# q and k turned by DMA transposes instead of TensorE transposes, with the projections in one run

## The diff under test

The transposes of q and k leave TensorE's, ScalarE's and VectorE's programs. SP's queue has a DMA transpose of [128, 1024] bf16 for every 128 tokens instead, four for q and four for k in a tile, straight from the normed rows to QF or KF. The normed q is written to PT (the buffer of the probabilities), the normed k stays in TM. On TensorE v, q and k now follow each other without halves between them, and twelve halves follow k, where there were three, two, three and two. SP's queue has the four transposes of q ahead of the tile's first refills, and each of the first four refills is followed by one transpose of k.

```diff
-AFTER_Q, AFTER_QT, AFTER_K, AFTER_KT = 3, 2, 3, 2
+AFTER_K = 12
 # pe_program
-            def qk_transpose(kind, g):
-                for tc in range(TCN):
-                    t.wait_ge(nrm_done, nu_n(kind, g, 1, tc) + 1)
-                    take(tc)
...
                     if ci == 0 and qb == 0:
-                        t.wait_ge(kt_ev, kt_n("q", g, 3) + 1)
+                        for tc in range(TCN):
+                            t.wait_ge(qt_ld[tc], 16 * (g + 1))
+                            t.wait_ge(kt_ld[tc], 16 * (g + 1))
                     if kc == TCN:
-                        t.wait_ge(kt_ev, kt_n("k", g + 1, 3) + 1)
+                        t.wait_ge(kt_ld[0], 16 * (g + 2))
...
                 project("q", g, 0)
                 project("q", g, 1)
-                fill(AFTER_Q)
-                qk_transpose("q", g)
-                fill(AFTER_QT)
                 if g < LAST:
                     project("k", g + 1, 0)
                     project("k", g + 1, 1)
-                    fill(AFTER_K)
-                    qk_transpose("k", g + 1)
-                    fill(AFTER_KT)
+                fill(AFTER_K)
 # dve_program, norms and attend
+                        if kind == "q" and g > 0:
+                            v.wait_ge(av_done, 16 * g)
...
                         elif kind == "k":
-                            v.wait_ge(kt_done, kt_n("q", g - 1, tc) + 1)
...
+                            v.wait_ge(xt_done, 4 * g + tc + 1)
+                            v.wait_ge(kt_ld[tc], 16 * g)
...
-                            TM[:, o:o + 512].rearrange("p (h c) -> p h c", h=8),
+                            (PT if kind == "q" else TM)[:, o:o + 512].rearrange("p (h c) -> p h c", h=8),
...
                 if g < LAST:
-                    v.wait_ge(kt_done, kt_n("k", g + 1, qb) + 1)
+                    v.wait_ge(kt_ld[qb], 16 * (g + 2))
 # sp_program
+            def transpose_q(g):
+                if g > 0:
+                    s.wait_ge(qk_done, QK_END[g - 1])
+                for tc in range(TCN):
+                    s.wait_ge(nrm_done, nu_n("q", g, 1, tc) + 1)
+                    s.dma_start_transpose(QF[:, :].rearrange("p (ec t) -> p ec t", ec=DCN)
+                                          [:, :, 128 * tc:128 * tc + 128],
+                                          PT[:, 1024 * tc:1024 * tc + 1024]).then_inc(qt_ld[tc], 16)
+            def transpose_k(g, tc):
+                s.wait_ge(nrm_done, nu_n("k", g, 1, tc) + 1)
+                s.dma_start_transpose(KF[g % 2][:, :].rearrange("p (ec t) -> p ec t", ec=DCN)
+                                      [:, :, 128 * tc:128 * tc + 128],
+                                      TM[:, 1024 * tc:1024 * tc + 1024]).then_inc(kt_ld[tc], 16)
...
             store_wa("o", 1)
             store_wa("o", 0)
+            transpose_q(0)
             for j in range(8, HALVES):
                 store_gu(j)
+                if j in (8, 10, 12, 14):
+                    transpose_k(1, j // 2 - 4)
...
                 projected("q", g, 1)
                 load_wa("o", g, 0)
-                refill(AFTER_Q + AFTER_QT)
+                transpose_q(g)
                 if g < LAST:
                     projected("k", g + 1, 0)
                 load_wa("o", g, 1)
-                refill(AFTER_K + AFTER_KT)
+                if g < LAST:
+                    for tc in range(TCN):
+                        refill(1)
+                        transpose_k(g + 1, tc)
+                    refill(AFTER_K - 4)
+                else:
+                    refill(AFTER_K)
```

More of the change, by code:

```diff
@@ L70, in vu_n @@
     return 8 * g + 4 * eh + tc
-def kt_n(kind, g, tc):
-    return 4 + 8 * g + tc if kind == "q" else 8 * g + tc
 def wa_n(kind, g, eh):
@@ L212, in build_nc @@
         x00_ld = [mk(f"x00_ld{i}") for i in range(4)]
+        qt_ld = [mk(f"qt_ld{i}") for i in range(4)]
+        kt_ld = [mk(f"kt_ld{i}") for i in range(4)]
         out_st = mk("out_st")
-        xt_done, pj_done, kt_done = mk("xt_done"), mk("pj_done"), mk("kt_done")
+        xt_done, pj_done = mk("xt_done"), mk("pj_done")
         qk_done, av_done, at_done = mk("qk_done"), mk("av_done"), mk("at_done")
@@ L218, in build_nc @@
         dl_done = mk("dl_done")
-        ln_rt, xn_ev, sq_done, rt_done, kt_ev, v_ev = (mk("ln_rt"), mk("xn_ev"), mk("sq_done"),
-                                                       mk("rt_done"), mk("kt_ev"), mk("v_ev"))
+        ln_rt, xn_ev, sq_done, rt_done, v_ev = (mk("ln_rt"), mk("xn_ev"), mk("sq_done"),
+                                                mk("rt_done"), mk("v_ev"))
         ex_done, ao_ev, s_ev, th_done, yt_done = (mk("ex_done"), mk("ao_ev"), mk("s_ev"),
@@ L426, in pe_program @@
             project("k", 0, 1)
-            qk_transpose("k", 0)
             for g in range(NTILES):
@@ L501, in norms @@
                         a.activation(st(8 + r, 8), st(r, 8), AF.Sqrt).then_inc(rt_done, 1)
[L503 to L512, removed]
             def v_evict(g):
@@ L586, in act_program @@
             norms("k", 0)
-            qk_evict("k", 0)
             for g in range(NTILES):
@@ L602, in act_program @@
                 norms("q", g)
-                fill(AFTER_Q)
-                qk_evict("q", g)
-                fill(AFTER_QT)
                 if g < LAST:
                     norms("k", g + 1)
-                    fill(AFTER_K)
-                    qk_evict("k", g + 1)
-                    fill(AFTER_KT)
+                fill(AFTER_K)
                 for qb in range(TCN):
@@ L669, in norms @@
                         v.wait_ge(rc_done, u + 1)
-                        if kind == "k" and g == 0:
+                        if kind == "q" and g > 0:
+                            v.wait_ge(av_done, 16 * g)
+                        elif kind == "k" and g == 0:
                             v.wait_ge(xt_done, 4 + tc + 1)
                         elif kind == "k":
-                            v.wait_ge(kt_done, kt_n("q", g - 1, tc) + 1)
[L674 to L679, removed]
+                            v.wait_ge(xt_done, 4 * g + tc + 1)
+                            v.wait_ge(kt_ld[tc], 16 * g)
                         o = 1024 * tc + 512 * eh
                         v.scalar_tensor_tensor(
-                            TM[:, o:o + 512].rearrange("p (h c) -> p h c", h=8),
+                            (PT if kind == "q" else TM)[:, o:o + 512].rearrange("p (h c) -> p h c", h=8),
                             n8.unsqueeze(2).broadcast_to([128, 8, 64]), 1.0 / EPS_L2,
@@ L727, in attend @@
                 if g < LAST:
-                    v.wait_ge(kt_done, kt_n("k", g + 1, qb) + 1)
+                    v.wait_ge(kt_ld[qb], 16 * (g + 2))
                 else:
-                    v.wait_ge(kt_done, kt_n("q", g, qb) + 1)
+                    v.wait_ge(at_done, 4 * (g - 1) + qb + 1)
                 for par in range(2):
@@ L886, in sp_program @@
             load_x(2, XL, x0_ld)
+            for tc in range(TCN):
+                transpose_k(0, tc)
             s.dma_start(EB[:, :].rearrange("p (c n) -> p c n", c=2),
@@ L926, in sp_program @@
                 load_wa("o", g, 1)
-                refill(AFTER_K + AFTER_KT)
+                if g < LAST:
+                    for tc in range(TCN):
+                        refill(1)
[3 more added lines that the diff above has]
+                    refill(AFTER_K)
                 for j in range(4):
                     load_wd(g, j)
-                refill(HALVES - (AFTER_Q + AFTER_QT) - (AFTER_K + AFTER_KT) - 4)
+                refill(HALVES - AFTER_K - 4)
                 if g < LAST - 1:
```

## What the kernel has to compute

```python
xn = _layernorm(x)                                  # x: (32, 2048, 1024) float32
q, k = _l2norm(proj(xn, Wq)), _l2norm(proj(xn, Wk)) # 16 heads of 64
v = proj(xn, Wv)
attn = softmax(q @ k.T + alibi)                     # keys j with 0 <= j - i < 128 only
s = (attn @ v) @ Wo.T
gate, up = xn @ wg.T, xn @ wu.T                     # hidden 3072, int weights / 127
g = silu((silu(gate) * up) @ wd.T)
out = x + s * g
```

## The kernel as it stood

| | |
|---|---|
| time, median of 3 runs | 3244.93 us (3242.89 to 3481.7) |
| profiled execution, its time / its span | 3254.05 us / 3252.5 us |
| TensorE busy, granted clock | 3129.3 us (96%), 0.989 of full speed |
| VectorE, ScalarE, GpSimd busy | 49%, 37%, 4% |
| DMA queue q1 / q0, share of 16 engines | 43.5% / 13.9% |
| chain that ended last | TensorE 91%, DMA 7%, issue 1% |

### Profiler output for the unedited kernel

How to read it: one execution, slowest core, us unless ns; L and a number is a source line. 1 busy time by engine, 2 the same in 40 slices (tenths; PEclk the granted TensorE clock), 3 DMA queues, 4 the chain that set the end, 5 groups by cost and what they waited for, 6 DMA issues and landing times.

```text
span 3252.5 us, 57858 instructions; the slowest of 8 cores (3238.7 to 3252.5 us)
## 1 busy us (share of the span) xinstructions
PE 3129.3 (96%) x18964; PEld 1523.6 (47%) x19328; DVE 1578.4 (49%) x2887; ACT 1198.8 (37%) x2114; POOL 128.9 (4%) x228
## 2 busy tenths in 40 slices
PE   6877999999999999999999999999999999999998
PEld 3433444444444444444444444444444444444443
DVE  3541645546365453644536365454644536445353
ACT  3431433424344242433425344242433425334141
POOL 1110000000000000000000000000000000000000
PEclk9988999999999999999999999999999999999999
DMA  9999646465554645546455554645546455454453
GB/s 216 215 206 246 200 143 203 131 191 182 168 170 139 226 144 178 195 130 211 140 188 181 167 176 139 214 153 185 182 129 222 136 179 188 140 178 137 157 158 104
DMA packets 193774, 564.83 MB, mean 174 GB/s; under 512 B 21200, under 2 KB 21200, under 8 KB 176592
## 3 DMA queue, kind: packets, MB, share of 16 engines
q1 hardware_dynamic: 158672, 441.55, 43.5%
q0 software_dynamic: 34816, 119.55, 13.9%
HBM read 527.47 MB, written 60.82 MB: 181 GB/s over the span
## 4 chain that ended last, share of the span: by engine, by line
PE 91%; DMA 7%; issue 1%; DVE 0%; SPq 0%; ACT 0%; POOL 0%; DVEq 0%; POOLq 0%; ACTq 0%
PE psB L297 39%; PE psA L265 20%; PE psB L392 9%; PE psA L392 9%; PE psA L368 6%; PE psA L323 2%; DMA WGU<-wg 2%; PE psA L342 2%; PE psA L279 2%; DMA XE<-x 1%; DMA WD<-wd 1%; DMA WD<-wdT_s 1%; DMA wgT_s<-WGU 1%; PE psA L353 1%; DMA WA<-wq 1%
## 5 line engine op out<-in xcount | busy, mean ns | idle before, releaser
L297 PE MATMUL psB<-XN,WGU 128*128 128x512 bf16 x5908 | 1356.0, 380 | 36.0 <-DMA WGU<-wg 16.0
L297 PEld LDWEIGHTS psB<-XN,WGU 128*128 128x128 bf16 x6144 | 581.9, 98 | 690.9 <-issue 20.7
L265 PE MATMUL psA<-WA,XN 128*128 128x512 bf16 x2886 | 650.1, 383 | 35.1 <-DMA WA<-wq 10.1
L703 DVE SCALAR_TENSOR_TENSOR HID<-TH,psB 128x512 bf16<-128x512 f32 x384 | 264.1, 688 | 582.2 <-ACT TH L535 576.2
L265 PEld LDWEIGHTS psA<-WA,XN 128*128 128x128 bf16 x2944 | 288.2, 98 | 391.8 <-issue 57.4
L535 ACT ACTIVATE TH<-psB 128x512 f32<-128x512 f32 x384 | 232.2, 605 | 604.9 <-PE psB L297 604.6
L694 DVE TENSOR_TENSOR HID<-psB,HID 128x512 bf16<-128x512 f32 x384 | 264.6, 689 | 220.0 <-PE psB L297 205.7
L548 ACT ACTIVATE PT<-psA 128x512 bf16<-128x512 f32 x496 | 256.0, 603 | 94.2 <-PE psA L323 94.2
L392 PE MATMUL psA<-WD,HID 128*128 128x512 bf16 x990 | 226.8, 381 | 13.8 <-DMA WD<-wd 9.9
L494 ACT ACTIVATE SQ<-psA 128x512 f32<-128x512 f32 x256 | 152.2, 595 | 233.5 <-PE psA L265 208.3
L368 PE MATMUL psA<-WA,AOF 128*128 128x512 bf16 x1024 | 231.4, 379 | 0.2 <-issue 0.2
(11 more groups left out here) (68 smaller groups left out, 2017.5 us busy)
## 6 DMA issues: line engine op xcount, KB each, us to landing
WGU<-wgT_s SPq DMA_DIRECT2D x360, 256.0 KB, 2.7
WGU<-wuT_s SPq DMA_DIRECT2D x360, 256.0 KB, 2.7
WD<-wdT_s SPq DMA_DIRECT2D x90, 512.0 KB, 5.6
WA<-wdT_s SPq DMA_DIRECT2D x88, 512.0 KB, 5.2
out<-XE POOLq DMA_DIRECT2D x128, 256.0 KB, 3.9
WA<-wqT_s SPq DMA_DIRECT2D x30, 1024.0 KB, 5.9
XE<-x POOLq DMA_DIRECT2D x15, 2048.0 KB, 13.4
WA<-woT_s SPq DMA_DIRECT2D x30, 1024.0 KB, 5.1
```

Of the source, the lines that this page charges most:

```text
L265: i = t.matmul(bank(tc), XN[g % 2][:, 512 * dc + 128 * tc:512 * dc + 128 * tc + 128], w[:, 512 * dc:512 * dc + 512], start=(dc == 0), stop ...
L297: i = t.matmul(bank(b), w[:, 128 * dc:128 * dc + 128], XN[g % 2][:, 512 * dc:512 * dc + 512], start=(dc == 0), stop=(dc == DCN - 1))
L703: v.scalar_tensor_tensor(hid, TH[:, o:o + 512], 1.0, bank(4 + hc % 2), ALU.add, ALU.mult).then_inc(gt_done, 1)
```

## A guess before measuring

TensorE, busy for 96% of the span, was taken to bound the kernel: 3245 - 57 + 9 = 3197 us, a gain of 1.5%. The range was 3182 to 3360 us.

## Measured

Run time went down by 0.57%.

The changed kernel takes 0.9943 of the time of the kernel before, with a 95% interval of 0.9929 to 0.9957: a gain of 0.57%, or some 18.5 us of 3245 us. (The medians that were measured, 3295.36 us and 3350.53 us of 6 runs each, hold executions in which one die ran slower; the ratio leaves those out.) The profiled execution took 3223.37 us with a span of 3221.7 us.

The account below looks back on a forecast made before the run.

Parts of the forecast that it names:

- the term of 9 us for the first tile: First tile: TensorE waits for weights and buffers come free later behind twelve halves, so 9 us of the gain is lost.
- the 57 us: TensorE, 16 tiles: removing two groups of 32 transposes per tile, 1.78 us each, saves 57 us on the critical path.
- SP's queue holds out: SP's queue, each tile: eight transposes fit within about 35 us if each holds the queue for at most 3.6 us.
- The forecast of 3375 us: SP's queue: 5 us transposes make TensorE wait 11 us in each of 16 tiles, adding 180 us; over 2% slower: 0.28.

Follow-up runs that it names:

- a second set of runs: The changed kernel unaltered, run again on another chip against the kernel before on that chip: ratio 0.9942 (0.9922 to 0.9962).

## Review

### Why the prediction was wrong

The prediction was 3197 us, a gain of 1.5% made of 57 us taken off TensorE less 9 us lost in the first tile. Measured was a gain of 0.57%, 0.9929 to 0.9957 of the time before. The way was right and the range held it, but the gain was under half of what was forecast.

**The main cause: the first tile goes at the pace of the DMA engines, and the transposes gave them more to move.** In this tile (tile 0; the next is tile 1) the weights are read, cast and stored; the kernel before moved 71.27 MB by the start of tile 1 at 221 GB/s with the DMA engines' share at 1.00. The change moved 74.76 MB, also at 221 GB/s. Twelve transposes of 256 KB are 3.1 MB, and at that rate 14 us; by the 1.7 us of all 16 engines that one takes over the whole run, an estimate, it would be 20 us. Measured over the cores, tile 1 starts at 336.3 us (338.6 us in a second set of runs) instead of 319.6 us. Two experiments show it. With the twelve transposes of tile 0 alone back on TensorE, tile 1 starts at 319.3 us and the kernel takes 0.9866 of the time before, a gain of some 43 us in place of 18.5 us. With that kernel burdened with twelve plain copies of 256 KB that nothing waits for, it starts at 330.8 us and the kernel takes 0.9922. So the added bytes are most of the loss; 5 to 8 us of it are not accounted for by them.

**The step that failed** is the term of 9 us for the first tile, which measured 17 to 19 us at the start of tile 1 and some 25 us in the timed ratios (0.9943 against 0.9866). It counted that weight buffers come free later, as twelve gate/up halves now follow k in one run; that costs nothing that could be seen (319.3 us with this order and TensorE's transposes, 319.6 us before). It left out that the transposes themselves need the DMA engines, and counted them only as time on SP's queue. The profile before had the row for it: the DMA share is 9 in each of the first four slices and 4 to 6 in most later ones. In such a stretch TensorE waits for weights anyhow, so its transposes were probably free there, and three of the 32 groups in the sum were worth nothing either; this is argued and not tested.

**The wait that the trace names is not the main cause.** In the change TensorE waits 28.3 us in tile 0 for q's norms, VectorE before that 37.0 us for EB, the table by which it multiplies the exponentials of the scores; EB is loaded behind four transposes that hold SP for 34 us. Yet with EB loaded ahead of them tile 1 still starts at 333.1 us, and with the wait for EB moved to its first use at 334.4 us, against 319.3 us without the transposes on the same chip. The time comes back as waits for q's transposes and for WGU, the gate and up weights. EB's place is worth something between 2 us (by the tile's start) and 12 us (by the ratio, 0.9906 against 0.9942, from two chips).

**Right in the main: the 57 us** for 32 groups of transposes at 1.78 us of TensorE each, two in a tile. Tiles 1 to 13 fell from 196.06 us to 192.3 us, 3.8 us each where the sum had 2 x 1.78 = 3.56. With the next-to-last tile (201.1 to about 196.9 us) that is 53 us. Why a middle tile gained 0.2 us more than the sum says was not found. In the last tile the gain is missing: all cores have a wait for WGU there (1.2 to 2.9 us) that no core had before; its refills stand behind q's transposes with no k projection between. The tile went from 167.3 to about 169 us.

**Right: SP's queue holds out.** The prediction allowed a transpose 3.6 us of the queue. In a middle tile one holds SP for 1.22 us, and the medians to landing are 4.0 and 4.4 us. Between 345 us and the next-to-last tile's end no weight refill for the gate/up halves was waited for on any core; only pieces of the down projection's weights came late, 7.6 us in five waits on the slowest core (1.9 us before) and 0 to 1.4 us on the others. The forecast of 3375 us, for transposes of 5 us, did not come.

**Not in the sum: the slowest core counts.** In the timed runs of the second chip the mean span of the cores fell from 3240.8 to 3214.5 us, 26.3 us, but that of the slowest core from 3245.3 to 3227.0 us, 18.3 us. The cores stand further apart (slowest less mean 12.5 us instead of 4.5 us), and also with tile 0's transposes on TensorE (10.2 us). There some cores lose 2 to 6 us in tile 1 (192.3 to 198.3 us from core to core, where it was 196.4 to 196.6 us); the core with 198.3 us waits 4.0 us there for a piece of the down projection's weights. That the busier DMA engines do this (their share around the projections of a middle tile rose from 0.59 to 0.81) was not tested and stays open.

The sum of what was measured is 53 - 17.9 - 1.6 = 33.5 us off the mean core in the traces, where the timed runs of the second chip give 26.3 us. The profiled execution of the kernel before took 3254.05 us and its timed median was 3244.93 us, so the traces flatter the change; where that execution lost its 9 us can't be told. The forecast gain was 48 us and the measured one 18.5 us. Of the 29.5 us between, 9 are missing in the term for the first tile, 4 in the 57 us, 1.6 are the last tile's, 8 the slowest core's distance from the mean, and 7 are what traces and timed runs differ by.

**Of a transpose's price.** By the queue's share in the two profiles, 33.6 MB of transposes took about 215 us of all 16 engines, 156 GB/s (an estimate by difference, with whatever the other transfers of that queue were slowed counted in), where the queue had moved 441.55 MB in 43.5% of 3252.5 us, 312 GB/s. The Trainium skill's page "Advanced Engine Details and Errata" (section "X-Bar Transpose (TRN2)") says that transpose DMAs are as fast as regular ones, with 350 to 400 GB/s to be expected. This case does not agree: by this estimate they were half as fast as this kernel's plain transfers, and the measurement decides. Its page "DMA: Bandwidth & Descriptors" (section "Rules for kernel authors") says that spreading DMAs over several issuing engines gives no bandwidth, since all run on the same 16 DMA engines; the copies from ScalarE's queue, which cost 11.5 us in tile 0, agree.

### What to carry to other kernels

Work taken from a busy engine and given to the DMA engines is free only where those have time: read their share by stage, and charge each stage with its added bytes at its measured rate. A kernel with a loading stage and a steady stage can use both ways: with tile 0 on TensorE's transposes and the later tiles on DMA transposes this one took 0.9866 of the time, against 0.9943. A long wait named in a trace is not yet the cause; take it away, and see whether the time goes or moves.

### What the runs showed of the hardware that was not expected

Four transposes that hold SP's queue for 4.9 us in all in a middle tile held it for 34.18 us in tile 0, where the DMA engines' share was 1.06 from 60 to 110 us, and what stood behind them waited as long. While TensorE stood for 28.3 us there, its granted clock fell: 0.79 of full speed in the mean from 60 to 110 us, against 0.90 before. The next 32 projection matmuls took 8.47 us from 113.16 us at a mean of 0.83, where 64 at full clock (2.4 GHz) take 13.98 us; part of them ran at the lower level of 1.2 GHz. The longer stop cost no more of that than the shorter one of the kernel before: there the same matmuls, after a wait of 10.1 us, took 8.64 us at 0.81. The mean granted clock of the run was 0.986 after and 0.990 before, and in a middle tile it was 1.00 in both kernels.
